# New orders of the work, five experts alone, and transposes in four pauses of TensorE, in a decoder layer on eight cores

### What does this kernel compute?

```python
x = _layernorm(x + _L0_attn_ref(x, ...))              # linear attention, then a dense layer (GELU)
x = _layernorm(x + _L0_xattn_ref(x, ctx, ctx, ...))   # two softmaxes: a1 - lam * a2, over 375 keys
x = _layernorm(x + _L0_ffn_ref(x, ...))               # causal attention, then the experts:
# inside _L0_ffn_ref, h is [tokens, 256]; E = 8 experts, FFN = 512, the top two weighted
for e in range(E):
    w1 = w13[e, :FFN]
    w3 = w13[e, FFN:]
    g = jax.nn.silu(h @ w1.T) * (h @ w3.T)
    out = out + jnp.einsum('tf,hf->th', g, w2[e]) * wfull[:, e:e + 1]
```

### What does the change do?

The four lists get new orders. ALONE goes from 4 to 5, so that five experts run as lone units for A and again for B, and three as joint units: 5 + 6 + 5 units in place of 4 + 8 + 4. The stage of 13 unread transposes goes, and four such stages come: 3 after A.first0.1, 9 after B.w2_3 (between A.first1.0 and A.first1.1), 3 after A.first1.3, and 3 ahead of B.turn0, 18 in all. Only the parts of the lists around them are shown here.

```diff
-ALONE = 4
+ALONE = 5
...
 TENSOR_ORDER
-B.atT B.ctxT1 A.stack0 B.wo B.xk0 A.stack1 A.first0.0 A.first0.1 B.x1T B.xk1 A.first0.2 A.first0.3 B.h0 A.first0.4 A.first0.5 B.h1
...
-A.out1 B.turn0 idle1.0 A.adT1 B.first1.0 B.first1.1 A.wp1 B.first1.2 B.scores0.0 B.scores0.1 B.first1.3 B.first1.4 B.scores0.2
...
-m3.up1 B.caT m3.up2 B.cwo m3.up3 m2.down0 B.h2T m2.down1 B.lg m4.up0 m4.up1 m3.down0 m3.down1 m5.up2 m5.up3 m4.down0 m4.down1
...
+B.at1 A.xq0 A.xq1 B.xv0 B.atT A.stack0 B.wo B.xv1 B.xv2 A.stack1 A.first0.0 A.first0.1 idle0.0 A.first0.2 B.x1T A.first0.3
...
+A.first0.13 B.w2_0 A.first0.14 A.first0.15 B.w2_1 B.w2_2 A.turn0 A.first1.0 B.w2_3 idle0.1 A.first1.1 A.scores0.0 A.scores0.1
+A.first1.2 A.first1.3 idle0.2 A.scores0.2 A.first1.4 A.scores0.3 A.first1.5 A.scores0.4 A.first1.6 A.scores0.5 A.first1.7
...
+B.first0.14 B.first0.15 A.wp0 A.out1 idle1.3 B.turn0 B.first1.0 B.scores0.0 B.first1.1 B.first1.2 B.scores0.1 A.adT1 B.scores0.2
...
+m3.up1 m3.up2 B.cpT2 B.cpT3 m3.up3 B.cpv0 B.cpv1 m2.down0 m2.down1 B.cpvT m4.up0 B.caT m4.up1 B.cwo m4.up2 m4.up3 m3.down0 B.h2T
+m3.down1 B.lg m5.up0 m5.up1 m4.down0 m4.down1 m6.up2 m6.up3 m5.down0 m5.down1 m7.up0 m7.up1 m6.down0 m6.down1 m8.up2 m8.up3
...
-IDLE = {"idle1.0": 13}
+IDLE = {"idle0.0": 3, "idle0.1": 9, "idle0.2": 3, "idle1.3": 3}
```

More of the change, by code:

```diff
@@ L136 @@
 TENSOR_ORDER = """
-A.xT A.k rows0 A.q A.v A.kf0 A.qf0 rows1 A.ctxT0 A.kv0 A.kv1 B.xT A.ctxT1 A.at0 A.at1 B.k B.q A.atT B.v A.wo B.kf0 B.qf0 A.xk0
-A.x1T A.xk1 A.h0 A.h1 A.h2 A.h3 A.w2_0 A.w2_1 A.w2_2 A.w2_3 B.kv0 A.xv0 B.kv1 A.xv1 A.xv2 B.at0 A.x2T B.at1 A.xq0 A.xq1 B.ctxT0
-B.atT B.ctxT1 A.stack0 B.wo B.xk0 A.stack1 A.first0.0 A.first0.1 B.x1T B.xk1 A.first0.2 A.first0.3 B.h0 A.first0.4 A.first0.5 B.h1
-A.first0.6 A.first0.7 B.h2 A.first0.8 A.first0.9 B.h3 A.first0.10 A.first0.11 B.w2_0 A.first0.12 B.w2_1 A.first0.13 A.first0.14
@@ L141 @@
[L141 to L145, removed]
@@ L146 @@
-B.first0.5 A.scores1.6 A.scores1.7 A.adT0 B.first0.6 A.scores1.8 B.first0.7 A.values1.1 B.first0.8 B.first0.9 A.scores1.9
-A.scores1.10 A.scores1.11 B.first0.10 B.first0.11 A.values1.2 B.first0.12 B.first0.13 A.values1.3 B.first0.14 B.first0.15 A.wp0
-A.out1 B.turn0 idle1.0 A.adT1 B.first1.0 B.first1.1 A.wp1 B.first1.2 B.scores0.0 B.scores0.1 B.first1.3 B.first1.4 B.scores0.2
-B.scores0.3 B.scores0.4 B.first1.5 B.scores0.5 B.values0.0 B.scores0.6 B.first1.6 A.h1T B.scores0.7 B.first1.7 A.cqkv0 B.first1.8
@@ L150 @@
[L150 to L153, removed]
@@ L154 @@
-B.out1 m0.up0 m0.up1 m0.up2 B.adT1 A.lg B.wp1 m0.up3 m1.up0 m1.up1 m1.up2 B.h1T m1.up3 B.cqkv0 B.cqkv1 m0.down0 m0.down1 m2.up0
-B.kpT B.qpT m2.up1 B.cs0 B.cs1 m2.up2 B.cs2 B.cs3 B.cpT0 m2.up3 B.cpT1 m1.down0 B.cpT2 B.cpT3 m1.down1 B.cpv0 B.cpv1 m3.up0 B.cpvT
-m3.up1 B.caT m3.up2 B.cwo m3.up3 m2.down0 B.h2T m2.down1 B.lg m4.up0 m4.up1 m3.down0 m3.down1 m5.up2 m5.up3 m4.down0 m4.down1
-m6.up0 m6.up1 m5.down0 m5.down1 m7.up2 m7.up3 m6.down0 m6.down1 m8.up0 m8.up1 m7.down0 m7.down1 m9.up2 m9.up3 m8.down0 m8.down1
@@ L158 @@
-m10.up0 m10.up1 m9.down0 m9.down1 m11.up2 m11.up3 m10.down0 m10.down1 m12.up0 m12.up1 m12.up2 m12.up3 m11.down0 m11.down1 m13.up0
-m13.up1 m13.up2 m13.up3 m12.down0 m12.down1 m14.up0 m14.up1 m14.up2 m14.up3 m13.down0 m13.down1 m15.up0 m15.up1 m15.up2 m15.up3
-m14.down0 m14.down1 m15.down0 m15.down1
+A.xT A.k rows0 A.q A.v A.kf0 rows1 A.ctxT0 A.qf0 B.xT A.ctxT1 B.k A.kv0 A.kv1 B.q A.at0 A.at1 A.xk0 A.xk1 A.atT B.v A.wo B.kf0
+B.qf0 A.xv0 A.xv1 A.x1T A.xv2 A.h0 A.h1 A.h2 A.h3 A.w2_0 A.w2_1 A.w2_2 A.w2_3 B.ctxT0 B.ctxT1 B.kv0 B.kv1 B.xk0 B.xk1 A.x2T B.at0
@@ new lines @@
+B.at1 A.xq0 A.xq1 B.xv0 B.atT A.stack0 B.wo B.xv1 B.xv2 A.stack1 A.first0.0 A.first0.1 idle0.0 A.first0.2 B.x1T A.first0.3
+A.first0.4 A.first0.5 B.h0 A.first0.6 A.first0.7 B.h1 A.first0.8 A.first0.9 B.h2 A.first0.10 A.first0.11 B.h3 A.first0.12
+A.first0.13 B.w2_0 A.first0.14 A.first0.15 B.w2_1 B.w2_2 A.turn0 A.first1.0 B.w2_3 idle0.1 A.first1.1 A.scores0.0 A.scores0.1
+A.first1.2 A.first1.3 idle0.2 A.scores0.2 A.first1.4 A.scores0.3 A.first1.5 A.scores0.4 A.first1.6 A.scores0.5 A.first1.7
+A.values0.0 A.first1.8 A.scores0.6 A.scores0.7 A.first1.9 A.first1.10 A.scores0.8 A.first1.11 A.values0.1 A.first1.12 A.first1.13
@@ new lines @@
+A.scores0.9 B.x2T A.scores0.10 A.first1.14 A.first1.15 B.xq0 B.xq1 A.scores0.11 A.turn1 B.stack0 A.values0.2 A.values0.3
+A.scores1.0 A.scores1.1 A.scores1.2 A.out0 A.scores1.3 A.scores1.4 A.scores1.5 A.values1.0 B.stack1 B.first0.0 B.first0.1
+A.scores1.6 A.scores1.7 A.scores1.8 B.first0.2 A.values1.1 B.first0.3 B.first0.4 A.adT0 B.first0.5 B.first0.6 A.scores1.9
+B.first0.7 B.first0.8 A.scores1.10 B.first0.9 B.first0.10 B.first0.11 A.scores1.11 B.first0.12 A.values1.2 B.first0.13 A.values1.3
@@ new lines @@
+B.first0.14 B.first0.15 A.wp0 A.out1 idle1.3 B.turn0 B.first1.0 B.scores0.0 B.first1.1 B.first1.2 B.scores0.1 A.adT1 B.scores0.2
+A.wp1 B.first1.3 B.scores0.3 B.scores0.4 B.first1.4 B.scores0.5 B.first1.5 B.values0.0 A.h1T B.first1.6 A.cqkv0 A.cqkv1 B.first1.7
+B.scores0.6 B.first1.8 B.first1.9 B.scores0.7 B.scores0.8 B.values0.1 B.scores0.9 A.kpT A.qpT B.first1.10 B.scores0.10
+B.scores0.11 B.first1.11 A.cs0 B.first1.12 B.first1.13 A.cs1 A.cs2 A.cs3 A.cpT0 A.cpT1 B.values0.2 B.first1.14 B.first1.15 A.cpT2
@@ new lines @@
+A.cpT3 B.turn1 A.cpv0 A.cpv1 B.values0.3 B.scores1.0 B.scores1.1 A.cpvT B.scores1.2 B.out0 B.scores1.3 B.scores1.4 A.caT
+B.scores1.5 A.cwo B.values1.0 B.scores1.6 B.scores1.7 B.scores1.8 B.values1.1 B.scores1.9 B.scores1.10 B.scores1.11 A.h2T B.adT0
+B.values1.2 B.values1.3 A.lg B.wp0 B.out1 m0.up0 m0.up1 m0.up2 m0.up3 m1.up0 B.adT1 m1.up1 B.wp1 m1.up2 m1.up3 m0.down0 m0.down1
+B.h1T m2.up0 B.cqkv0 B.cqkv1 m2.up1 m2.up2 m2.up3 B.kpT B.qpT m1.down0 B.cs0 B.cs1 B.cs2 m1.down1 B.cs3 B.cpT0 m3.up0 B.cpT1
@@ new lines @@
+m3.up1 m3.up2 B.cpT2 B.cpT3 m3.up3 B.cpv0 B.cpv1 m2.down0 m2.down1 B.cpvT m4.up0 B.caT m4.up1 B.cwo m4.up2 m4.up3 m3.down0 B.h2T
+m3.down1 B.lg m5.up0 m5.up1 m4.down0 m4.down1 m6.up2 m6.up3 m5.down0 m5.down1 m7.up0 m7.up1 m6.down0 m6.down1 m8.up2 m8.up3
+m7.down0 m7.down1 m9.up0 m9.up1 m8.down0 m8.down1 m10.up2 m10.up3 m9.down0 m9.down1 m11.up0 m11.up1 m11.up2 m11.up3 m10.down0
+m10.down1 m12.up0 m12.up1 m12.up2 m12.up3 m11.down0 m11.down1 m13.up0 m13.up1 m13.up2 m13.up3 m12.down0 m12.down1 m14.up0 m14.up1
@@ L161 @@
+m14.up2 m14.up3 m13.down0 m13.down1 m15.up0 m15.up1 m15.up2 m15.up3 m14.down0 m14.down1 m15.down0 m15.down1
 """.split()
 VECTOR_ORDER = """
-A.xT_sb init pd_sb A.v_sb A.kf_sb rows1_sb A.qf_sb A.kv_sb B.xT_sb sel A.den A.rden lam0 A.at_sb B.v_sb lam2 A.sum1 A.stats1
-A.mean1 A.dev1 A.x1 B.kf_sb B.qf_sb A.xk_lo A.sum2 A.stats2 A.mean2 A.dev2 A.y A.stats3 A.mean3 B.kv_sb A.x2 A.xv_sb B.den B.rden
-B.at_sb A.xq_lo B.sum1 B.stats1 B.mean1 B.dev1 B.x1 A.mx0.0 A.mx0.1 A.mx0.2 A.mx0.3 A.mx0.4 A.mx0.5 A.mx0.6 A.mx0.7 A.mx0.8
@@ L167 @@
[L167 to L178, removed]
@@ L179 @@
-A.out_mv m13.hg m13.gu m12.acc1 m14.hg m14.gu m13.acc1 m15.hg m15.gu m14.acc1 m15.acc1 B.out_mv A.out B.out
+A.xT_sb init pd_sb A.v_sb rows1_sb B.xT_sb A.kf_sb A.qf_sb A.kv_sb sel lam0 A.den A.rden A.at_sb B.v_sb lam2 A.sum1 A.xk_lo
+A.stats1 A.mean1 A.dev1 A.x1 B.kf_sb B.qf_sb A.xv_sb A.sum2 A.stats2 A.mean2 A.dev2 A.y A.stats3 A.mean3 B.kv_sb A.x2 B.xk_lo
+B.den B.rden B.at_sb A.xq_lo B.sum1 B.stats1 B.mean1 B.dev1 B.x1 A.mx0.0 A.mx0.1 A.mx0.2 A.mx0.3 A.mx0.4 A.mx0.5 A.mx0.6 A.mx0.7
+A.mx0.8 A.mx0.9 A.mx0.10 A.mx0.11 A.mx0.12 A.mx0.13 A.mx0.14 A.mx0.15 A.hi0 A.max0 B.xv_sb A.mx1.0 B.sum2 B.stats2 B.mean2 B.dev2
@@ new lines @@
+A.mx1.1 A.mx1.2 B.y A.mx1.3 A.mx1.4 A.mx1.5 A.mx1.6 B.stats3 A.mx1.7 A.mx1.8 B.mean3 A.mx1.9 A.mx1.10 A.mx1.11 B.x2 A.mx1.12
+A.mx1.13 A.mx1.14 A.mx1.15 A.hi1 A.max1 B.xq_lo A.rec0 A.out0_sb A.diff0 A.square0 A.ms0 B.mx0.0 A.subw0 B.mx0.1 A.adw0 B.mx0.2
+B.mx0.3 B.mx0.4 B.mx0.5 B.mx0.6 B.mx0.7 B.mx0.8 B.mx0.9 B.mx0.10 B.mx0.11 B.mx0.12 B.mx0.13 B.mx0.14 B.mx0.15 B.hi0 A.rec1 B.max0
+A.out1_sb A.diff1 A.square1 A.ms1 B.mx1.0 A.subw1 A.adw1 B.mx1.1 B.mx1.2 A.sum4 A.stats4 A.mean4 B.mx1.3 A.dev4 A.h1n B.mx1.4 A.x3
@@ new lines @@
+B.mx1.5 B.mx1.6 B.mx1.7 B.mx1.8 A.cosine A.kp A.qp B.mx1.9 A.kpT_sb B.mx1.10 B.mx1.11 A.cm0 A.cx0 A.cm1 A.cx1 A.cm2 A.cx2 A.cm3
+B.mx1.12 A.cx3 B.mx1.13 B.mx1.14 B.mx1.15 B.hi1 B.max1 A.rca A.ca B.rec0 B.out0_sb B.diff0 B.square0 B.ms0 B.subw0 A.x4 A.h2n
+B.adw0 B.rec1 B.out1_sb B.diff1 B.square1 A.lg_sb B.ms1 B.subw1 B.adw1 A.lmax A.gt m0.hg m0.gu B.sum4 B.stats4 B.mean4 A.eq A.tie
+B.dev4 A.ahead B.h1n B.x3 m1.hg m1.gu B.cosine B.kp A.place B.qp B.kpT_sb A.top A.kept A.total A.rtotal A.weights B.cm0 B.cx0
@@ L180 @@
+B.cm1 B.cx1 B.cm2 B.cx2 B.cm3 B.cx3 m0.acc0 m2.hg m2.gu B.rca B.ca m1.acc0 m3.hg m3.gu B.x4 B.h2n B.lg_sb B.lmax B.gt B.eq m2.acc0
+m4.hg m4.gu m3.acc0 m5.hg B.tie B.ahead B.place m5.gu m4.acc0 m6.hg m6.gu B.top m7.hg B.kept B.total m7.gu B.rtotal B.weights
+m6.acc0 m6.acc1 m8.hg m8.gu m9.hg m9.gu m8.acc0 m8.acc1 m10.hg m10.gu m11.hg m11.gu m10.acc0 m10.acc1 m12.hg m12.gu m11.acc1
```

(17 more changed lines are left out.)

### What does the profiler show before the change?

One profiled execution on the slowest core, in us unless ns is written; L12 is line 12 of the kernel. 1 busy time (PEld: TensorE's weight loads), 2 busy tenths in 40 slices (PEclk: granted clock), 3 DMA queues, 4 the chain that ended last, 5 costly groups with the idle time before them and its releaser, 6 DMA issues.

```text
span 241.2 us, 4026 instructions; the slowest of 8 cores (236.8 to 241.2 us)
## 1 busy us (share of the span) xinstructions
...
## 2 busy tenths in 40 slices
...
GB/s 119 213 304 262 91 15 130 52 0 42 138 226 309 266 3 27 234 4 0 3 0 0 149 114 1 58 205 64 200 0 0 82 183 247 36 242 0 0 0 38
DMA packets 10946, 24.46 MB, mean 101 GB/s; under 512 B 1790, under 2 KB 8112, under 8 KB 9648
## 3 DMA queue, kind: packets, MB, share of 16 engines
...
## 4 chain that ended last, share of the span: by engine, by line
PE 66%; ACT 11%; DVE 10%; issue 9%; POOL 3%; POOLq 0%; DVEq 0%
PE psum L1155 33%; PE psum L1526 7%; PE psum L1370 5%; PE psum L1394 4%; ACT big L749 4%; PE psum L1407 4%; PE psum L1325 3%; POOL SMX L544 2%; ACT QS L698 2%; ACT QS L705 2%; DVE MX L945 2%; PE psum L1164 2%; PE psum L1180 1%; PE psum L1444 1%; PE psum L1486 1%
## 5 line engine op out<-in xcount | busy, mean ns | idle before, releaser
L945 DVE TENSOR_REDUCE MX<-psum 112x1 f32<-112x375 f32 x64 | 32.7, 543 | 9.2 <-PE psum L1370 8.7
L727 ACT ACTIVATE TH<-psum 128x448 f32<-128x448 f32 x16 | 8.7, 542 | 53.5 <-PE psum L1155 53.5
L1127 DVE SCALAR_TENSOR_TENSOR HG<-TH,psum 128x448 f32<-128x448 f32 x16 | 9.9, 620 | 36.4 <-ACT TH L727 36.4
L1155 PE MATMUL psum<-H2T,FF_RAW 128*128 128x112 f32 (+1 forms) x192 | 29.5, 313 | 0.0
L1155 PEld LDWEIGHTS psum<-H2T,FF_RAW 128*128 128x128 f32 x192 | 28.7, 203 | 0.7 <-ACT H2T L770 0.3
L716 ACT ACTIVATE STAGE<-psum 125x448 f32<-125x448 f32 x48 | 23.9, 542 | 11.2 <-PE psum L1394 10.6
L1370 PE MATMUL psum<-KS,QS 128*112 128x376 f32 x64 | 23.2, 413 | 0.7 <-ACT QS L705 0.4
L1155 PE MATMUL psum<-H2T,LATE_RAW 128*128 128x112 f32 (+1 forms) x128 | 20.8, 315 | 0.0
L1155 PEld LDWEIGHTS psum<-H2T,LATE_RAW 128*128 128x128 f32 x128 | 19.7, 191 | 1.1 <-issue 0.7
L1394 PE MATMUL psum<-QS,KS 128*125 128x448 f32 x48 | 18.8, 455 | 1.6 <-ACT QS L705 1.0
L544 POOL TENSOR_TENSOR SMX<-SMX,MHALF 112x8 f32<-112x8 f32 (+1 forms) x6 | 8.3, 1386 | 58.2 <-DVE SMX L985 50.7
...
## 6 DMA issues: line engine op xcount, KB each, us to landing
...
```

The source lines that it names most:

```text
L945: dve.tensor_reduce(MX[:, G * g + j:G * g + j + 1], MB[u][c][h % 2][0:S, 0:SK], AX, ALU.max, negate=True).then_inc(mx, 1)
L1127: dve.scalar_tensor_tensor(HG[q % 2][:], TH[q % 2][:], 1.0, gate, ALU.add, ALU.mult).then_inc(hg_sb, 1)
L1155: ins = pe.matmul(o, l, r, start=(t == 0), stop=(t == len(parts) - 1))
```

### How fast was the old version?

| | |
|---|---|
| time, median of three (lowest, highest) | 243.9 us (241.82, 245.03) |
| profiled execution, time | 243.48 us |
| profiled execution, span of the slowest core (3) | 241.2 us |
| spans of the eight cores | 236.8 to 241.2 us |
| granted TensorE clock, mean, core 3 | 0.940 |
| granted TensorE clock, mean, all cores | 0.940 to 0.962 |
| busy: TensorE / VectorE / ScalarE / GpSimd | 92% / 54% / 39% / 16% |

### What did the forecast say?

From about 70 us, dependent vector and scalar chains in cross and causal attention, and TensorE, bound it. 243.9 + 1.1 (lone units) - 2 (waits) - 2 (transposes, new order) = 240.9, taken as 241.3 us for the slowest core; range 236.8 to 245.6.

### What happened to the run time?

The kernel now needs 4.2% less time.

The changed kernel takes 235.59 us (median of four runs, 232.56 to 236.23); the kernel before took 244.26 us beside it (241.82 to 245.03). The ratio is 0.9584, 95% interval 0.9524 to 0.9645: 4.2% faster. Each ratio here is taken from the faster of two groups of runs alone (for the changed kernel 232.56 and 234.98 us), so it differs from the ratio of the medians, which is 0.9645.

The account below looks back on a forecast made before the run.

Parts of the forecast that it names:

- I estimate 2 us back there and by the new order: Before the maxima and the second sequence's turn: 18 transposes against 13, bearing on at most two dips, plus new order, win 2 us.
- 14 us of lost clock: Whole span of the kernel before: at mean granted clock 0.940, 14 us are lost.
- four dips of 1.0 to 2.0 us: Windows 84-88, 104-108, 124-128, 144-148 us: clock 0.74, 0.70, 0.50, 0.58 loses 1.0, 1.2, 2.0, 1.7 us, following TensorE pauses.
- A further dip, before 30 us, stays as it is: Start of the kernel, before 30 us: a further clock dip was forecast to stay unchanged.
- The transposes: In TensorE's pauses: 18 against 13, about 0.1 us each, mostly in lost time, bearing on at most two dips.
- The fifth lone expert: Expert units: two become lone, costing TensorE 1.1 us; the first, in the second sequence's causal part, removes about 2 us of waits.
- The way to a slower time: First maxima's transposes 13 to 3: dip at 104 us grows, new one at 70-76; 1.1 us lone units, 2.5 clock, 247.5 us.
- 0.4 us for the slowest of eight: Whole time: 240.9 us taken as 241.3, as part was worked out for one core and the slowest of eight counts.

### Why was the prediction wrong?

The direction was right, the size was not: 241.3 us (236.8 to 245.6) was forecast, 2.6 us less than the 243.9 us before, and the kernel takes 235.6 us, 8.7 us less than the 244.3 us measured beside it.

**Main cause.** TensorE spends far less time at half clock. The mean granted clock of the cores went from 0.940 to 0.962 up to 0.978 to 1.000. Leaving every stage of the old kernel in its place and only filling four late pauses of TensorE with transposes that nobody reads took it from 243.9 to 237.2 us: 6.7 of the 8.7 us, with no better interleaving at all. A core at full clock spans 230.8 us with the old orders and 228.6 us with the new ones, so that the orders and the fifth lone expert themselves are worth about 2.2 us and the clock the other 6.5 or so.

**The step that failed: "I estimate 2 us back there and by the new order".** It sized the clock term at 2 us; it is about 6.5 us. The prediction had 14 us of lost clock in hand, listed four dips of 1.0 to 2.0 us and tied them to pauses of TensorE, but then asked only how far the 18 unread transposes reach, two dips at most. It didn't ask whether the new orders close the four pauses with useful matmuls. They close three. Near 80 us pauses of 0.95 and 1.19 us, waits for ScalarE's copies that the prediction didn't name, became one of 0.40 us, and a stretch at half clock on all eight cores is gone. Near 120 us the waits for the causal exponentials fell from 3.2 to 0.5 us, and the stretch on seven cores is gone. Near 140 us a wait of 1.24 us for the normalised difference is gone, with the stretch on six cores. Near 100 us a pause of 2.0 us became one of 2.1 us, and five of eight cores fall there as before. Following A.turn1, A.values0.2, A.cpT0 to 3 and B.adT1 through both lists, name by name, could have shown this.

**"A further dip, before 30 us, stays as it is": wrong.** It stood on seven of eight cores and stands on one, in the profiled executions. Why isn't settled. On six cores A.kv0 waited for VectorE, and TensorE stood for 0.40 us near 15 us; the new list has B.xT, A.ctxT1 and B.k ahead of A.kv0 besides what stood there, and this pause is gone. Making it 1.4 to 1.6 us long gave the dip to all 16 cores of two kernels; filling it with four transposes left it on 14 of 32 cores, against 27 of 32 without. But two cores of the kernel before fell without this pause, and seven of the changed kernel wait 0.15 to 1.15 us for a transfer near 14 us, of which one falls. So the pause raises the chance, and something else that the new orders changed has a part. Where the dip stays on one core of the eight, the time isn't saved: the core with it ended 3.7 us after the next one in the changed kernel's profiled execution.

**The transposes: right that they do little.** With their counts at zero and all else of the change kept, the kernel took 236.0 us against 235.6; by the ratios to the kernel before they may be worth up to 1.8 us, which isn't clear of the noise. They do cover a pause of 1.32 us near 65 us, behind which four of eight cores fell to half clock without them.

**The fifth lone expert: its price was right, its gain too small.** The prediction had 1.1 us more matmul time and 2 us fewer waits. A lone up part takes 0.53 us more than a joint one after, too, in TensorE's timeline (start, us):

```profile
190.39 3.19 PE L1155 MATMUL psum<-H2T,IN_RAW 128*128 128x224 f32 x16
...
195.14 3.72 PE L1155 MATMUL psum<-H2T,LATE_RAW 128*128 128x112 f32 x32
```

But between the first expert matmul and the second sequence's gate logits the waits went from three of 1.2, 0.9 and 0.8 us to none that the profile lists. From the first expert matmul to its end TensorE needs 93.2 us in place of 96.2, both at full clock, where the prediction had a net of 0.9 us (up to 0.4 of the 3.0 us is A's gate logits, which moved ahead of that matmul). With only the old orders from the first expert matmul on and four lone experts put back, the kernel took 238.4 us, 2.8 us more. How much of the 3.0 us the fifth lone expert gives by itself, and how much the orders around it, was not taken apart.

**The way to a slower time didn't come.** It had the dip near 104 us grow, with three transposes there in place of 13, and a new one at 70 to 76 us. The pause near 100 us stayed (2.0 us before, 2.1 us now), and so did the dip: five of eight cores had one of 3.4 us there, and five have one now. The nine transposes near 65 us keep the other one away: with none, four of eight cores fall between 67 and 72 us. So the change leaves a pause near 100 us and, on five cores, 1.7 us of lost clock behind it; with 26 transposes there, in the old orders, no core fell.

**Eight cores.** The prediction read one core and added 0.4 us for the slowest of eight. Each core has its own dips: in one execution of the kernel before core 0 had none at the start and core 3 lost 5.1 us to it. The slowest is the one that drew most of them, so a change can take a dip from most cores and gain little in the metric while one core of eight still falls: filling the pause near 15 us took 1.7 us off the median core and nothing off the time.
